# A graph network's table of edge rows, laid out by partition

### What is the reference?

```python
h = relu(layernorm(x));  x = x + L0(h)          # degree-normalised sum
h = relu(layernorm(x));  x = x + L1(h, edge_attr_17)
h = relu(layernorm(x))
# L2: each _mlp is relu(h @ W + b), then a normalisation over all rows
node_feat = _mlp(h, W_node, ...)
edge_feat = _mlp(edge_attr_4, W_edge, ...)
message = _mlp(concatenate([h[src], h[dst], edge_feat], axis=1), W_msg, ...)
x = x + segment_sum(message, dst) + node_feat
h = relu(layernorm(x))
# L3: attention over 8 heads of 12
score = exp(clip(sum(K_h[src] * Q_h[dst] / sqrt(12) * E), -5, 5))
x = x + segment_sum(V_h[src] * score, dst) / (segment_sum(score, dst) + 1e-6)
```

### What was edited?

The table's rows are numbered by partition, then group, then tile, instead of group, tile, partition. All four transfers of the table go through this view.

```diff
-        keep_groups = keep_rows.rearrange("(g u p) k -> p g u k", u=GT, p=EP)
+        keep_groups = keep_rows.rearrange("(p g u) k -> p g u k", u=GT, p=EP)
```

### What does the profiler show before the change?

The page is one execution under the profiler, slowest core; times in us unless marked ns, Lnnn a source line. Parts: engine busy times, 40 slices in busy tenths (PEclk is TensorE's granted clock), DMA queues, the critical chain, the costliest instruction groups (busy, mean ns, idle before and its releaser), DMA issues. The chain is left out here.

```text
span 3821.1 us, 68766 instructions
## 1 busy us (share of the span) xinstructions
PE 2682.2 (70%) x16255; PEld 2066.5 (54%) x16255; DVE 2819.4 (74%) x10751; ACT 1551.0 (41%) x3221; POOL 2376.2 (62%) x1826
## 2 busy tenths in 40 slices
PE   6688878874999688888886678773443288886332
PEld 1277767763666465665564455553333277776221
DVE  7888888864887699999997888973444488885332
ACT  0022222212454688888885344431111066662000
POOL 6478777776886777773332655534555565552777
PEclk9888888875777899999998898995555588886555
DMA  9666666665332677776664777756777532221222
GB/s 320 169 133 135 132 122 132 132 103 60 78 79 57 181 225 220 221 225 207 203 205 123 208 216 221 219 161 179 204 208 208 143 80 73 73 74 35 61 60 46
DMA packets 575757, 566.81 MB, mean 148 GB/s; under 512 B 409420, under 2 KB 465158, under 8 KB 574851
## 3 DMA queue, kind: packets, MB, share of 16 engines
q1 hardware_dynamic: 359425, 393.50, 37.0%
q0 software_dynamic: 185600, 85.32, 13.4%
q10 hardware_dynamic: 30594, 86.60, 6.6%
HBM read 344.66 MB, written 259.93 MB: 158 GB/s over the span
## 5 line engine op out<-in xcount | busy, mean ns | idle before, releaser
L538 POOL DMA_INDIRECT x_table<-l_tot,l_to x200 | 403.6, 2018 | 128.3 <-DMA x_table<-l_tot,l_to 73.3
L1288 POOL DMA_INDIRECT edge_rows<-x_table,dst_i x200 | 242.2, 1211 | 283.9 <-SPq L1260 195.6
L1876 POOL DMA_INDIRECT out_dram<-edge_rows,end_i x200 | 238.3, 1192 | 250.9 <-issue 157.4
L1529 POOL DMA_INDIRECT l_x<-x_table,l_idx x200 | 257.4, 1287 | 211.6 <-issue 181.7
L641 PEld LDWEIGHTS l_plook<-deg_h,l_hot 128*125 128x125 f16 x3200 | 327.1, 156 | 93.0 <-issue 92.9
L641 PE MATMUL l_plook<-deg_h,l_hot 128*125 128x196 f16 x3200 | 335.9, 274 | 40.1 <-DVE l_sq L766 27.1
L1529 POOL DMA_INDIRECT l_x<-out_dram,l_idx x200 | 246.5, 1232 | 178.7 <-issue 170.9
L520 POOL DMA_INDIRECT l_x<-in_x_dram,dst_i x200 | 251.1, 1255 | 116.8 <-issue 92.2
L972 POOL DMA_INDIRECT out_dram<-l3b_o,l3b_idx x200 | 242.4, 1212 | 120.6 <-issue 116.7
L1364 PE MATMUL n_pt<-ident,n_c 128*96 128x128 f32 x1566 | 209.6, 277 | 127.5 <-ACT n_c L1342 122.9
L1342 ACT ACTIVATE n_c<-n_x,n_shift,n_rstd 128x96 f32<-128x96 f32 (+1 forms) x783 | 290.2, 458 | 10.8 <-DVEq L1439 10.8
(11 more groups left out here) (280 smaller groups left out, 7616.8 us busy)
## 6 DMA issues: line engine op xcount, KB each, us to landing
n_x<-x_table SPq DMA_DIRECT2D x145, 384.0 KB, 3.3
x_table<-in_x_dram SPq DMA_DIRECT2D x16, 2343.8 KB
n_ag<-agg_table SPq DMA_DIRECT2D x97, 384.0 KB
x_table<-n_x SPq DMA_DIRECT2D x97, 384.0 KB
f_table<-n_f ACTq DMA_DIRECT2D x97, 384.0 KB, 3.9
agg_table<-zeros ACTq DMA_DIRECT2D x48, 768.0 KB, 4.7
l_row<-in_dst_dram SPq DMA_DIRECT2D x101, 244.1 KB
n2b_ft<-f_table SPq DMA_DIRECT2D x49, 384.0 KB
```

Source lines behind the costliest of these rows:

```text
L538: pool.indirect_dma_start(x1, bass.IndirectOffsetOnAxis(ap=to[g % R][:, u:u + 1], axis=0), TOT[g % R][:, u, :], None, compute_op=ALU.add). ...
L1288: pool.indirect_dma_start(U[:, t, 0:D], None, x2, bass.IndirectOffsetOnAxis(ap=dst_i[:, t:t + 1], axis=0)).then_inc(s_xd, 16)
L1529: pool.indirect_dma_start(X[at.slot][:, u, :], None, table, bass.IndirectOffsetOnAxis(ap=idx[at.slot][:, u:u + 1], axis=0)).then_inc(s_gat ...
L1876: pool.indirect_dma_start(out, bass.IndirectOffsetOnAxis(ap=end_i[:, t:t + 1], axis=0), U[:, t, 0:D], None, bounds_check=top, oob_is_err=F ...
```

### How long did it take before?

| | |
|---|---|
| time, median of 3 | 3812.02 us |
| profiled execution: its own time / its span | 3822.88 us / 3821.1 us |
| busy PE / DVE / ACT / POOL | 2682.2 / 2819.4 / 1551.0 / 2376.2 us |
| granted TensorE clock, mean | 0.792 |
| q1 (SyncE's queue) | 359425 packets, 393.50 MB, 37.0% of 16 engines |
| DMA packets in all | 575757, 566.81 MB, mean 148 GB/s |
| of these under 512 B | 409420 |

### Faster or slower?

The edit saved 0.54% of the run time.

The kernel takes 3784.53 us (median of 6 runs, 3777.07 to 3792.55) against 3809.36 us before (6 runs): ratio 0.9946, 95% interval 0.9922 to 0.997, or about 21 us by the ratio and 25 us by the medians. The profiled execution took 3778.93 us, its span is 3777.2 us.

The account below looks back on a forecast made before the run. It took transfers to bound the middle stage, VectorE to be busy most of the edge stage and scatters to fill the last; 0.8 us times 50 groups made 40 us, plus 5 made 45, giving 3767 us, range 3718 to 3806.

Parts of the forecast that it names:

- Which packets merge: Table transfers: base store and both loads go from 500 packets to 125 each; the store from edge_rows keeps 384 B pieces.
- Last stage, no gain: Last stage: cannot gain, since 200 scatters at 1.2 us, with 0.3 us of issue behind each, make 300 of its 305 us.
- Edge stage, 5 us: Layer 2's edge stage: VectorE is busy 388 of 450 us and hardly waits for a transfer, so 5 us gained.
- Middle stage, 40 us: Stage behind the edge stage: bound by transfers; merging saves 4 to 14 engine-us a group, taken as 0.8 us times 50.
- Uneven engines would make this larger: Middle stage: DMA share 0.72 while everyone waits for transfers hints at uneven engines, making the 0.4 to 1.2 us saving larger.
- The strongest way to the other side: Middle stage: stores scattered at 76.8 KB take longer in memory, 1 us a group, about 3835 us; chance of slower 0.07.

### Why was the prediction wrong in size and right in direction?

**The main cause of the measured 21 to 25 us.** Three of the table's four transfers in each of 50 groups of edges now have 125 packets of 1536 B instead of 500 of 384 B. The base store, which layer 2's edge stage (2130 to 2580 us before) makes into the table, gave the larger part: after it, SyncE had stalled 2.0 us and 2.5 us in a typical group at the issues of the target rows and the edge features; now those issues take 0.3 us. With only that store merged the stalls were gone, the edge stage took 417 us against 422 to 429 in four traces with it unmerged, and the kernel took 0.9961 of the time before, or 8 us less than with nothing merged (3795.3 for 3803.6, 2 to 12 by resampling). The load of the stage behind it (2592 to 3016 us before, here the middle stage) gave some 9 us by its traces: 406 and 408 us for that stage in two traces with it merged, 412 to 422 in four without; in timed runs of the load alone this could not be told from nothing (0.9976, against 0.9977 and 0.9988 with nothing merged). That the stall delays the rows that VectorE's comparison needs fits that operation's idle time, 19.9 us before and 5.5 after; the chain from stall to comparison is read from the traces, not tried by itself. TensorE's granted clock is part of the picture: over the edge stage it was 0.92 to 0.96 in the four traces with the stalls and 0.96 and 0.98 in the two with the store merged, and TensorE's busy time for the same matmuls fell by 10.8 us, as much as the stage (10.6). Whether the clock carries the gain or adds to it is open, and so is why store and load, each timed alone against nothing merged (8.3 and 1.5 us), don't add up to 21 us.

**Which packets merge: right.** The forecast was 125 packets for the base store and the loads of the middle and the last stage, 500 still for the store from rows 416 B apart. The queue lost 56250 packets, exactly three times 50 times 375.

**Last stage, no gain: right.** GpSimd's 200 scatters span 302 us in both traces.

**Edge stage, 5 us: too small, it gave about 11 by the traces (8 by the timed run).** The argument was that VectorE is busy 388 of 450 us and hardly waits for transfers. It left out the 20 us that VectorE lost ahead of its comparison with the target rows, 13 of them put down to TensorE and 7 to that transfer, and SyncE's own issues, which took 4.0 us a group longer than they do now.

**Middle stage, 40 us: this is the step that failed, it gave about 9.** Two terms of its sum were too large, the packet time that merging saves and what a saved engine-us is worth. The forecast took 24 to 45 ns for a packet of 384 B in the crowded stage and 61 ns for a merged one, so 4 to 14 engine-us of a group's 98, and of the resulting 0.4 to 1.2 us a group chose 0.8. Measured were 25.0 and 68.3 ns: 500 x 25.0 is 12.5 engine-us, 125 x 68.3 is 8.5, and 4.0 are saved, the low end of the range, 4% of the group's sum. The 45 ns had no row behind it, while the 24 ns had one. A packet four times as large costs 2.7 times as much. And 4.0 of 98 engine-us, turned into time as the forecast did, make 0.35 us a group or 17 us, still twice what was measured: the forecast spread the saving over all 16 engines, and the next point shows why that doesn't hold.

**"Uneven engines would make this larger": the fact was right, the conclusion wrong.** A share of 0.72 while everybody waits was read as uneven engines, which would make the gain larger. The trace shows only 4 to 7 packets in flight for 31% of the middle stage, before and after alike. A transfer of 125 partitions lasts as long as five engines need for its packets (500 x 24.3 ns / 5 = 2.43 us for one that lasts 2.65), and what counts is how long it holds them. Load and store together had taken 5.25 us; the merged load takes 2.48 and the store 2.93. That is no shorter in sum, so the load's saving is partly lost again; the issue behind the store fell from 1.9 to 0.6 us, which may be where the 9 us come from, but no run tries it. With every transfer cut into 120 and 5 partitions, the old layout took 3760.6 us (0.9871) and the new one 3753.8 us (0.9848), the middle stage 386 and 384 us. The cut was worth more than twice the larger packets, and it was not what the change touched.

**The strongest way to the other side did not happen.** Rows scattered at 76.8 KB were feared to cost 1 us a group; the 3835 us given for it don't follow from the forecast's own terms, which make 3812 - 45 + 50 = 3817. With the packets held at 384 B, the new places took 0.9977 of the time before and the old ones 0.9988: no harm to be seen.

That the time fell inside the stated range (3718 to 3806 us) is owed to its width and to an edge stage that gave twice its forecast; the main term was over four times too large.

### What carries over to other kernels?

Before you merge the packets of a transfer, find out on how many engines it runs: count the packets in flight, or divide packets x ns by its duration. By both, a transfer over 125 partitions held five engines here, and cutting the table's four transfers at partition 120 gained more than a layout that made its packets four times as large. Price a merged packet by rows of both sizes from the same stage, and look at how long the issue instructions behind a large transfer take: one that took 2 us here fell to 0.3 when the store ahead of it was merged or cut, and the delay had fallen on all transfers issued behind it. Look at the granted clock of a stage before you put its time down to transfers. And where traces of the same packets differ by 8 us in a stage, judge a gain of that size by several.

### What did the runs show of the hardware?

- A packet took 22 ns at 384 B, 65 ns at 1536 B and 159 ns at 4096 B (medians of the middle stage, SyncE's queue): about 8 ns and 0.037 ns a byte, the 8 ns being an estimate from these three. So merging four rows of 384 B saves a quarter of their packets' time by these medians (65 for 88 ns), and a third by the means (68.3 for 100).
- SyncE's issues behind the base store stalled for 2.0 and 2.5 us with 500 packets in the store (100 on each of five engines, by the reading above), and not with 125 on five engines or 500 on fifteen. Behind the middle stage's store of 500 packets the issue took 1.90 us when the load ahead had 500 packets too, and 0.61 when it had 125. The limit was not measured.
- In the edge stage, from first to last base store, the same 1979 matmuls took 338.8 us of TensorE at a granted clock of 0.94 before and 323.5 us at 0.98 after the change.
- The first stage, the same in all kernels, started its last scatter between 880.7 and 905.9 us in eight traces: that one stage varies by as much as the whole effect measured here.
